# A fused tokenizer, attention and expert kernel: keys, second copies and pixel loads by other routes, and an opening in parts

## What was changed

- The keys: the normed tokens are stored to device memory, loaded in the order of the keys (`raw_keys`), and ScalarE adds 1/D while it copies them to `keys`. TensorE's `keys_turned` is gone.
- The tokens' second copy: the tokens are transposed once. Each half is written to its own partitions, and four transfers copy it to the other 64.
- The experts' biases: one product of 128 x 408. The shares come through device memory in three groups of rows (rounded, rounded, rest), and `b3` holds the rounded part, the rest and the rounded part.
- The pixels: quarters 0 and 1 go through SyncE's queue, quarters 2 and 3 through ScalarE's, among ScalarE's other work.
- The opening: the weights' preparation is cut into parts with semaphores of their own, placed among step 1's work.
- The residual of the attention moves from VectorE to GpSimd.
- The orders of work and the table of banks are new in all steps (not shown).

```diff
 # SyncE
+            load_image(Step(0), range(2), range(1))
...
+                if S.runs("E"):
+                    k = S.side("E")
+                    sp.wait_ge(norm_step[1], S.count("E", 5))
+                    if S.has("E", 2):
+                        sp.wait_ge(key_rows_loaded[k], 32 * (S.image("E") // 2))
+                    for h in range(2):
+                        sp.dma_start(key_rows[k, h * HALF:(h + 1) * HALF].rearrange("(t r) d -> r t d", t=TT),
+                                     xn[1][:, :].rearrange("r (t h d) -> r t h d", t=TT, h=2)[:, :, h]
+                                     ).then_inc(key_rows_stored, 16)
+                if more and S.at > 0:
+                    load_image(Step(S.at + 1), range(1, 2), range(BAND))
+                if S.runs("E"):
+                    sp.wait_ge(key_rows_stored, 32 * S.count("E", 1))
+                    if S.has("E", 2):
+                        sp.wait_ge(keys_ready, S.count("E", 1, back=2))
+                    n = P * (NT - 1)
+                    sp.dma_start(raw_keys[:, k, 0:NT - 1, :], key_rows[k, 0:n].rearrange("(t p) d -> p t d", p=P)
+                                 ).then_inc(key_rows_loaded[k], 16)
+                    sp.dma_start(raw_keys[0:TOK - n, k, NT - 1, :], key_rows[k, n:TOK]
+                                 ).then_inc(key_rows_loaded[k], 16)
+                    j = S.ring1("E")
+                    wait_read(sp, use(S, "norm1"))
+                    if S.has("E", RING1):
+                        for h in range(2):
+                            wait_read(sp, last_use(S, "scores_t", NT - 1, h))
+                    for part in range(2):
+                        for h in range(2):
+                            cols = slice(h * HALF, (h + 1) * HALF)
+                            sp.dma_start(x1[part][(1 - h) * D:(2 - h) * D, j, cols].bitcast(F32),
+                                         x1[part][h * D:(h + 1) * D, j, cols].bitcast(F32)).then_inc(tokens_doubled[j], 16)
...
+                    if S.has("T", 1):
+                        sp.wait_ge(shares_split, S.count("T", 1, back=1))
+                    for first in BIAS_ROWS:
+                        sp.dma_start(raw_shares[first:first + 2 * E_, :], share_rows[k].rearrange("h e t -> (h e) t")
+                                     ).then_inc(shares_loaded, 16)
 # TensorE
+                    pe.matmul(bank[:, 0:HALF], b3[:, :], shares[:, :], start=True, stop=False)
-                    for t in range(TT):
-                        for rows in HALVES:
-                            pe.matmul(bank[rows, t * ROWS:(t + 1) * ROWS], b3[:, t, rows], exact_t[:, S.side("F"), :],
-                                      start=(t == 0), stop=False)
...
-            def keys_turned(S):
...
+            def norm1_turned(S):
                 if S.runs("E"):
-                    pe.wait_ge(norm1_doubled, S.count("E", 1))
+                    pe.wait_ge(norm_step[1], S.count("E", 5))
+                    turn_tokens(S, "norm1", xn[1])
...
             def fill_1(S):
-                prepare(S)
+                prepare_query(S)
+                prepare_first(S)
+                prepare_score(S)
                 patches_turned(S)
-                norm1_turned(S, 0)
-                norm1_turned(S, 1)
+                prepare_expert(S)
+                norm1_turned(S)
+                query(S)
                 embed(S)
-                query(S)
+                prepare_bias(S)
 # ScalarE
+            def load_rest(S, t, first):
+
+                S = Step(S.at + 1)
+                if S.runs("X"):
+                    k = S.ring("X")
+                    if S.has("X", RING):
+                        wait_read(act, USES[S.at - RING, ("patches",)])
+                    rows = x[S.image("X"), 0].rearrange("(t r p) (c w) -> r c t p w", t=TT, p=PATCH, w=2 * PATCH)
+                    n = SIDE // 2
+                    for i in range(4) if first else range(4, BAND):
+                        act.dma_start(pixels[i * n:(i + 1) * n, k, t, :].rearrange("c (p w) -> c p w", p=PATCH),
+                                      rows[i, :, t]).then_inc(rest_loaded[k], 16)
+
+            def shares_high(S):
+                if S.runs("F"):
+                    act.wait_ge(shares_loaded, 48 * S.count("F", 1))
+                    if S.has("F", 1):
+                        act.wait_ge(chunks_done, S.count("F", CHUNKS, 1, back=1))
+                    act.activation(shares[0:96, :], raw_shares[0:96, :], ACT.Copy).then_inc(shares_rounded, 1)
...
-            def double1(S):
...
-            def copy_keys(S, i):
+            def add_keys(S):
                 if S.runs("A"):
...
+                    last = TOK - P * (NT - 1)
+                    act.activation(keys[:, S.ring1("A"), 0:NT - 1, :], raw_keys[:, k, 0:NT - 1, :], ACT.Copy,
+                                   bias=1.0 / D)
+                    act.activation(keys[0:last, S.ring1("A"), NT - 1, :], raw_keys[0:last, k, NT - 1, :], ACT.Copy,
+                                   bias=1.0 / D).then_inc(keys_ready, 1)
 # VectorE
             def fill_1(S):
-                prepare(S)
                 total1(S)
+                prepare_turned(S)
+                prepare_first(S)
                 variance1(S)
-                low1(S, 0)
-                low1(S, 1)
+                prepare_score(S)
+                prepare_expert(S)
+                low1(S)
                 add_bias(S)
+                prepare_spread(S)
+                prepare_router(S)
+                prepare_eyes(S)
+                prepare_bias(S)
...
+            def shares_low(S):
+                if S.runs("F"):
+                    dve.wait_ge(shares_rounded, S.count("F", 1))
+                    low = slice(BIAS_ROWS[2], 96)
+                    dve.tensor_tensor(shares[low, :], raw_shares[low, :], shares[low, :].bitcast(F32), ALU.subtract
+                                      ).then_inc(shares_split, 1)
```

More of the change, by code:

```diff
@@ L117 @@
+    ("F", ("hidden2", 4), 5),
+    ("B", ("scores_t", 6, 0), 7),
+    ("B", ("scores_t", 6, 1), 2),
+    ("E", ("query", 0), 3),
+    ("E", ("query", 1), 1),
+    ("T", ("hidden1", 0), 4),
+    ("T", ("hidden1", 1), 6),
+    ("F", ("moe",), 7),
+    ("A", ("shift",), 2),
+    ("P", ("norm2",), 0),
+    ("B", ("blend",), 3),
+    ("F", ("hidden2", 5), 5),
+    ("T", ("weights",), 2),
 )
@@ L156 @@
[L156 to L173 removed]
+        ("E", ("norm1",), 5),
@@ new lines @@
+    (
+        ("T", ("router",), 4),
+        ("A", ("scores", 0, 0), 3),
+        ("A", ("scores", 0, 1), 1),
+        ("A", ("scores", 1, 0), 0),
+        ("A", ("scores", 1, 1), 2),
+        ("B", ("scores_t", 0, 0), 3),
+        ("B", ("scores_t", 0, 1), 6),
+        ("T", ("logits",), 4),
+        ("A", ("scores", 2, 0), 1),
+        ("A", ("scores", 2, 1), 2),
+        ("B", ("scores_t", 1, 0), 7),
+        ("B", ("scores_t", 1, 1), 4),
+        ("P", ("attn", 0), 3),
+        ("P", ("attn", 1), 6),
+        ("B", ("scores_t", 2, 0), 1),
+        ("B", ("scores_t", 2, 1), 5),
@@ new lines @@
+        ("B", ("scores_t", 6, 1), 4),
+        ("F", ("hidden2", 4), 5),
+        ("F", ("hidden2", 5), 1),
+        ("T", ("hidden1", 0), 3),
+        ("T", ("hidden1", 1), 7),
+        ("A", ("shift",), 0),
+        ("R", ("back",), 4),
+        ("T", ("weights",), 3),
+        ("P", ("norm2",), 5),
+    ),
+    (
+        ("A", ("scores", 0, 0), 7),
+        ("A", ("scores", 0, 1), 3),
+        ("T", ("router",), 4),
+        ("A", ("scores", 1, 0), 5),
+        ("A", ("scores", 1, 1), 1),
+        ("F", ("hidden1", 2), 7),
+        ("F", ("hidden1", 3), 4),
+        ("T", ("logits",), 3),
+        ("B", ("scores_t", 0, 0), 0),
+        ("B", ("scores_t", 0, 1), 6),
+        ("A", ("scores", 2, 0), 4),
+        ("A", ("scores", 2, 1), 7),
+        ("P", ("attn", 0), 5),
+        ("P", ("attn", 1), 1),
+        ("B", ("scores_t", 1, 0), 0),
+        ("B", ("scores_t", 1, 1), 3),
+        ("B", ("scores_t", 2, 0), 4),
+        ("B", ("scores_t", 2, 1), 6),
+        ("F", ("hidden2", 0), 5),
+        ("A", ("scores", 3, 0), 1),
+        ("A", ("scores", 3, 1), 3),
+        ("F", ("hidden1", 4), 0),
+        ("F", ("hidden1", 5), 7),
+        ("A", ("scores", 4, 0), 5),
+        ("A", ("scores", 4, 1), 6),
+        ("F", ("hidden2", 1), 4),
+        ("B", ("scores_t", 3, 0), 2),
+        ("B", ("scores_t", 3, 1), 1),
+        ("A", ("scores", 5, 0), 0),
+        ("A", ("scores", 5, 1), 3),
+        ("F", ("hidden2", 2), 7),
+        ("B", ("blend",), 2),
+        ("F", ("hidden2", 3), 5),
+        ("F", ("hidden2", 4), 6),
+        ("A", ("scores", 6, 0), 1),
+        ("A", ("scores", 6, 1), 3),
+        ("B", ("scores_t", 4, 0), 0),
+        ("B", ("scores_t", 4, 1), 4),
+        ("F", ("moe",), 7),
+        ("R", ("back",), 5),
+        ("F", ("hidden2", 5), 1),
+        ("T", ("hidden1", 0), 4),
+        ("T", ("hidden1", 1), 0),
+        ("B", ("scores_t", 5, 0), 6),
+        ("B", ("scores_t", 5, 1), 5),
```

(172 more changed lines are left out.)

2521 lines of the change are left out of this document (1164 added, 1357 removed).

## What the kernel has to compute

```python
def reference(x, txt, ...):                              # all float32
    h = patches_8x8(x) @ tok_W.T + tok_b                 # (32, 784, 64)
    h = concatenate([h, txt], axis=1)                    # (32, 816, 64)
    n = layernorm(h)
    Q, K, V = n @ Wq + bq, n @ Wk + bk, n @ Wv + bv
    h = h + softmax(Q @ K.T / 8) @ V                     # 816 x 816 for each image
    n = layernorm(h)
    logits = softmax(relu(n @ r_w1 + r_b1) @ r_w2 + r_b2)   # 6 experts, the best 2 weighted
    h = h + sum(share_e * (relu(relu(n @ w1_e + b1_e) @ w2_e + b2_e) @ w3_e + b3_e))
    return h
```

## Where the time went without the edit

| | before |
|---|---|
| time, median of 3 | 954.35 us |
| profiled execution, its own time | 951.72 us |
| profiled execution, span | 949.9 us |
| TensorE clock granted, mean | 0.998 |
| PE busy | 899.2 us (95%) |
| DVE busy | 743.5 us (78%) |
| ACT busy | 517.0 us (54%) |
| POOL busy | 414.6 us (44%) |
| DMA packets | 159,888, 56.11 MB |

### Profiler output for the unedited kernel

One profiled execution on the slowest core, in us unless ns is written; L12 is line 12 of the kernel. 1 busy time (PEld: TensorE's weight loads), 2 busy tenths in 40 slices (PEclk: granted clock), 3 DMA queues, 4 the chain that ended last, 5 costly groups with the idle time before them and its releaser, 6 DMA issues.

```text
span 949.9 us, 22891 instructions
## 1 busy us (share of the span) xinstructions
PE 899.2 (95%) x7322; PEld 583.3 (61%) x7322; DVE 743.5 (78%) x2085; ACT 517.0 (54%) x1217; POOL 414.6 (44%) x482
## 2 busy tenths in 40 slices
PE   1389999999999999999999999999999999999996
PEld 1276656666666666666666666666766666656542
DVE  0368778888888888888898888888988888788573
ACT  0046656565565655555666655655656556555431
POOL 2246644455444544555445444554444445433220
PEclk9999999999999999999999999999999999999999
DMA  2111033332233333332233333322333332202343
GB/s 29 17 17 17 7 64 62 71 71 59 43 60 73 73 63 71 72 69 44 50 72 73 66 69 71 69 51 42 71 73 71 65 71 67 55 22 63 76 108 78
DMA packets 159888, 56.11 MB, mean 59 GB/s; under 512 B 121627, under 2 KB 159772, under 8 KB 159772
## 3 DMA queue, kind: packets, MB, share of 16 engines
q1 hardware_dynamic: 157064, 54.37, 29.1%
q10 hardware_dynamic: 2708, 0.28, 0.2%
HBM read 47.27 MB, written 7.31 MB: 57 GB/s over the span
## 4 chain that ended last, share of the span: by engine, by line
PE 86%; DVE 3%; DMA 3%; SPq 2%; issue 2%; POOL 2%; ACT 1%; DVEq 0%; POOLq 0%; ACTq 0%
PE work L1176 15%; PE work L1150 15%; PE work L1192 14%; PE work L1210 7%; PE work L1137 7%; PE work L1161 6%; PE work L1290 3%; PE work L1308 3%; PE work L1202 2%; PE work L1219 2%; PE work L1268 2%; PE work L1247 2%; DMA spread<-share_rows 2%; PE work L1332 2%; PE work L1256 1%
## 5 line engine op out<-in xcount | busy, mean ns | idle before, releaser
L1807 ACT ACTIVATE probs<-work 128x408 f32<-128x408 f32 (+1 forms) x448 | 210.2, 511 | 117.1 <-PE work L1150 115.3
L2442 DVE TENSOR_REDUCE row_max<-work 128x1 f32<-128x408 f32 (+1 forms) x448 | 238.6, 572 | 13.0 <-PE work L1161 11.8
L1176 PE MATMUL work<-probs,keys 128*64 128x408 f32 x896 | 173.0, 509 | 0.0
L974 POOL TENSOR_TENSOR max_diag<-ident,minus_max 128x512 fp32r<-128x512 f32 (+2 forms) x96 | 60.0, 639 | 243.1 <-DVE minus_max L2453 243.0
L1192 PE MATMUL work<-act,w 128*64 128x408 f32 x768 | 153.3, 515 | 2.1 <-DVE scaled L2465 2.0
L1820 ACT ACTIVATE act<-work 128x408 f32<-128x408 f32 x192 | 97.5, 515 | 79.6 <-PE work L1192 62.0
L2465 DVE SCALAR_TENSOR_TENSOR scaled<-work,minus_b,spread 128x408 f32<-128x408 f32 x192 | 118.9, 635 | 10.3 <-DMA spread<-share_rows 6.1
L944 POOL TENSOR_TENSOR rstd<-var,minus_half 102x8 f32<-102x8 f32 x64 | 104.8, 1638 | 49.9 <-DVE var L2339 49.9
L1176 PEld LDWEIGHTS work<-probs,keys 128*64 128x64 f32 x896 | 61.2, 137 | 74.6 <-issue 73.0
L1161 PE MATMUL work<-x_hi,query_hi 64*128 64x408 f32 x448 | 95.8, 399 | 2.2 <-DVE row_max L2442 1.4
L2337 DVE TENSOR_REDUCE squares<-sq 102x8 f32<-102x512 f32 x64 | 43.3, 677 | 68.9 <-POOL sq L937 68.8
(11 more groups left out here) (154 smaller groups left out, 1614.1 us busy)
## 6 DMA issues: line engine op xcount, KB each, us to landing
spread<-share_rows SPq DMA_DIRECT2D x128, 306.0 KB, 5.5
pixels<-in_x SPq DMA_DIRECT2D x882, 7.0 KB
out<-result SPq DMA_DIRECT2D x32, 196.0 KB
share_rows<-exact_t SPq DMA_DIRECT2D x32, 19.1 KB, 1.4
h<-in_txt SPq DMA_DIRECT2D x32, 8.0 KB
out<-result SPq DMA_DIRECT2D x32, 8.0 KB
pixels<-in_x ACTq DMA_DIRECT2D x14, 7.0 KB
w<-in_L_ffn_expert_w SPq DMA_DIRECT2D x4, 48.0 KB
```

Source lines behind the costliest of these rows:

```text
L1176: mm = pe.matmul(bank[h * D:(h + 1) * D, 0:HALF], keys[:, S.ring1(stage), t, :], probs[:, S.prob(stage, t), h * HALF:(h + 1) * HALF], star ...
L1807: act.activation(probs[0:n, S.prob("B", t), h * HALF:(h + 1) * HALF], take_from(u)[0:n, 0:HALF], ACT.Exp, scale=SCALE).then_inc(drained[u. ...
L2442: dve.tensor_reduce(row_max[0:n, t, h:h + 1], work[u.bank][0:n, 0:HALF], AX.X, ALU.max).then_inc(drained[u.bank], 1)
```

## A guess before measuring

TensorE, busy all 600 us of the steady stretch, was taken as the limit, 27.3 us an image falling to 25.5. 954 less 54 us (1.8 us over some 30 images) less 13 us in the opening gave 887 us, range 866 to 922.

## Timing with the edit

The edit saved 1.5% of the run time.

The kernel after takes 939.93 us (median of 4 runs, 937.56 to 941.21) beside 954.22 us of the kernel before on the same chip. The ratio is 0.9849, with a 95% interval of 0.9829 to 0.987: faster by 1.5%, 14 us, where 67 us were forecast. Its profiled execution has a span of 935.8 us.

The account below looks back on a forecast made before the run.

Parts of the forecast that it names:

- the six other images: Images outside the 24 steps, among some 30 forecast to gain 1.8 us each, 54 us in all.
- what TensorE's relief brings in a steady step: Steady stretch, 200 to 800 us: TensorE's 27.3 us an image falls to a 25.2 us limit, taken as 25.5.
- the removed products: TensorE, 22 images: key, transpose and bias products, 70.8 us less 7.6 for the new one; 2.1 us each counted.
- correction by one factor for all rows (832 to 600): Steady stretch: TensorE's rows overlap, adding to about 832 us in 600, so 2.9 us an image counts as 2.1.
- ScalarE's limit: Steady images: ScalarE rises from 16.2 to 22.6 us, sometimes delaying TensorE, 25.5 us not 25.2; slower case 30.2, chance 0.06.
- The sum: Whole kernel: 954 less 54 us for some 30 images and 13 us in the opening gives 887 us.
- the transfers cost nothing: Whole kernel: extra transfers run beside the work at a DMA share of 0.32 and add 0 us.
- The opening: First images: sums wait until 38.83 us behind weights' preparation, tokens ready at 19.5; up to 19 us could go, 13 counted.

## Looking back

### Why the prediction was wrong

67 us were forecast and 14 came. The start of `wts`, which VectorE makes once for each image, marks the steps: an opening up to the third image, 24 steps up to the 27th, and the end. Of the missing 53 us, 27.5 are in the 24 steps (43.2 forecast at 1.8 us each, 15.7 measured), 21.9 at the end (10.8 forecast for the six other images, 11.1 us lost) and 3.6 in the opening (13 against 9.4).

**The step that failed: what TensorE's relief brings in a steady step.** The forecast took TensorE, busy for all 600 us of the stretch, as what sets the step. It counted the removed products, less the new one, as 2.1 us an image, left TensorE's other products as they were, and gave 1.8 us of it to the step. The step fell by 0.65 us, from 27.01 to 26.36.

*The removed products were sized too large.* Adding up what the chain of waits gives them in 12 steady steps of the kernel before, where the chain runs on TensorE alone, the key products advance the engine by 0.70 us, the four spare transposes by 0.43 and the old bias product by 0.70; the new bias product takes about 0.4. That is 1.4 us, not 2.1. Two of the chain's rows of the kernel before show the prices:

```profile
412.33 0.70 PE work L1202 x16
...
425.58 0.70 PE work L1268 x13
```

13 key products advance the engine by 0.70 us, while each is listed with a mean length of 249 or 273 ns. A correction by one factor for all rows (832 to 600) was too mild for the small products.

*TensorE's other products became slower.* This is the main cause of the rest. TensorE still sets the step after the change. With the old bias product put back alone it had 0.56 us more to do and the step rose by 0.53 us (934.87 us in all, by way of a shorter end). With VectorE's row maxima halved, some 50 us less work in the stretch, the step stayed at 26.35 us (936.5 us). So the 1.4 us did leave TensorE, and 0.8 us came back in the same stream: the products that both kernels have take 0.8 us a step longer, 0.47 of it in the seven pairs of products for the scores (1.82 to 2.29 us from start to start). These 2.29 us stay within 0.05 us when VectorE's maxima are halved, when ScalarE's issues are left out and when the old bias product is back. They differ by where a pair stands among the other products. Three rows of the chain of the kernel after show pairs of the same shape at 0.19 to 0.45 us:

```profile
404.73 0.38 PE work L1257 x2
...
414.93 0.19 PE work L1257 x2
...
426.93 0.45 PE work L1257 x2
```

The order of TensorE's work is new in all steps, and the forecast gave it no price. That the order alone makes the difference is inferred from these rows; no run put the old order back.

*A second limit stood close behind.* In the kernel before, VectorE waited for TensorE only 0.45 us a step. With 1.4 us of TensorE's products left out there, and nothing else changed, the step fell by 0.27 us, from 27.01 to 26.74 (941.23 us), and VectorE's wait for TensorE by the same. Freeing VectorE alone (half row maxima, 51 us less work in the stretch) left the step at 26.98 us. So TensorE's relief by itself could have brought about 0.3 us. That this second limit is VectorE's order, with its 2.7 us wait for GpSimd, is read from its waits. It was not isolated: a kernel with both engines relieved stayed at 27.06 us a step, but its edit had added a wait of 0.44 us in front of the query product. The new order on VectorE moved this limit away: its wait for GpSimd's squares fell from 2.7 to 1.1 us in each step, and it now waits 1.3 us for TensorE's scores. Whether that order could be had only because the tokens' doubling is gone from ScalarE stays open. In a kernel built on the one before, with TensorE relieved, VectorE's part of the norm that waits for GpSimd moved behind four maxima and the doubling kept, the time rose to 1018.59 us.

**ScalarE's limit: wrong cause.** The forecast added 6.4 us of issues to ScalarE's work. With 14 of them left out of each image, from the sixth on, the kernel took 941.17 us and the step stayed at 26.36 us. In the timeline of the kernel after, the issues run beside ScalarE's own work (one of 0.41 us starts at 425.08 us, within a copy from 424.95 to 425.46) or while it would wait for TensorE.

**The end of the kernel: left out.** The sum applied the same gain to the last images. From the 27th image on, the kernel after needs 140.0 us, where the one before needed 128.9. The shares for the bias product return from device memory 4.8 to 5.8 us after their last issue, behind the four spreading loads, and ScalarE holds the exponentials until they land. In the last images there is little other work to put in between. With the old bias product put back alone the end took 126.1 us and the kernel 934.87 us; with only these loads issued before the spreading ones, 130.8 us and 936.3 us. So the bias product's new way is a loss within a change that gains; the forecast had said that the transfers cost nothing. Part of the loss can be TensorE's clock, which fell to 0.50 for 6.8 us three times in this end, after stretches in which TensorE stood half idle, and never before the last product of the kernel before. How much is the wait and how much the clock isn't separated.

**The opening: right in kind, a third too large.** 13 us were counted, since the first image's tokens wait for the weights' preparation. The first image's `wts` is ready 13.3 us earlier (104.45 against 117.70 us), the third's only 9.4 us. Between the two, from 118.4 to 125.2 us, the clock of the kernel after was at 0.50. With the old bias product put back it was not, and there the lead of the first image, 11.0 us, was kept (11.2 us at the third). That the clock took the rest is likely, and not isolated.

**The sum, as measured:** 9.4 us of the opening, 24 x 0.65 = 15.7 us of the steps, less 11.1 us at the end, give the 14.1 us between the spans.

### What to carry to other kernels

- An engine without a gap in the profile is a limit, but not always the only one. Before counting its relief in full, look at how long each other in-order engine waits for it in one step. That wait is about all that the other engine can give; its waits for third engines stay. Leaving out some work that changes no handover measures it in one run.
- When a change brings a new order of work, the products that it doesn't touch get new prices too. Here they took back 0.8 of 1.4 us.
- A round trip through memory that a steady step hides is paid in full in the last steps of a pipeline, and the gaps that it leaves can lower TensorE's clock besides. Count the end by itself, and price each part of a combined change alone.
- The time of a product is its advance in the chain, not its listed length.

### What the runs showed that was not expected

- A TensorE busy share near 100% did not mean a full stream. With one pass of scores left out, 244 instructions fewer in the stretch, it was still shown as busy for 599.33 of 600 us. Two products of 408 columns there start within 10 ns of each other and are each listed with about 345 ns, while the next two start 180 ns later. The Trainium skill says so in "Perfetto Trace Analysis", section "Identifying the Most-Contended Engine": the matmul busy share is a poor measure of how near the engine is to its peak. The trace agrees.
- The clock column can't be taken at its word in the opening. It shows 1.00 for the first 60 us of the kernel before, but the same eight products take twice as long there as in a steady step (start, length):

```profile
47.95 1.92 PE L1290 MATMUL work<-embed_w,patches 128*98 128x128 f32 x8
...
407.90 1.04 PE L1290 MATMUL work<-embed_w,patches 128*98 128x128 f32 x8
```

  The trace has no clock record before 62.7 us in the kernel before and before 29.7 us in the kernel after. By the pace of its products, TensorE ran at the lower of its two levels, 1.2 GHz, up to there in both (in the kernel after the eight take 2.00 us at 27.82 us). The mean of 0.998 for the kernel before leaves this stretch out. In the kernel after it stood at that level again from 33.1 us, and these windows show it (busy us of each engine, then granted clock):

```profile
30.00:35.00 5.00, 0.75 (x4) 0.78 (x4) 2.79 (x19) 0.24 (x1) 0.00 (x0) 0.81 0.30 29
35.00:40.00 5.00, 3.09 (x14) 2.38 (x13) 3.10 (x10) 0.00 (x0) 1.18 (x2) 0.50 0.35 60
```

  TensorE had been busy for 0.75 of 5 us, and ran at 0.50 until 46.7 us and again from 50.1 to 57.0 us. What this cost wasn't measured by itself.
- Issuing 14 transfers an image from a busy ScalarE cost nothing that a run could show (26.36 us a step with and without them).
